# Attention softmax sums: the key-tile pair additions on GpSimd as two operations of 1024 columns a step in place of four of 512

### Which function is being tuned?

```python
# x (4,1024,512), ctx (4,1024,512), mask (4,1024); 16 heads of 32
Q = proj(layernorm(x), Wq, bq); K = proj(ctx, Wk, bk); V = proj(ctx, Wv, bv)
scores = einsum('bhqd,bhkd->bhqk', Q, K) / sqrt(32)
scores = where(mask == 0, -1e9, scores)
attn = softmax(scores, axis=-1)
out = einsum('bhqk,bhkd->bhqd', attn, V)
x = x + tanh(g_xattn[0]) * (out.reshape(...) @ Wo.T + bo)
x = x + tanh(g_ffn[0]) * quantized_ffn(layernorm(x), W1, b1, W2, b2)
```

### Which lines change?

One GpSimd operation now adds the pairs of two heads (heads 0 and 1, then heads 2 and 3). It waits for the exponentials of both, and counts 2 on the semaphore on which the sum product waits. Nothing else is altered.

```diff
             def body(t, u, buf, first, prepare):
-                for i in range(SU):
+                for i in range(0, SU, 2):
                     s, h = divmod(i, GH)
-                    pool.wait_ge(exp_done, SU * (t + 1) + i + 1)
-                    nc.gpsimd.tensor_tensor(pair[:, s % 2, h], prob[:, s % 2, h, 0], prob[:, s % 2, h, 1], ALU.add).then_inc(pair_done, 1)
+                    pool.wait_ge(exp_done, SU * (t + 1) + i + 2)
+                    nc.gpsimd.tensor_tensor(pair[:, s % 2, h:h + 2], prob[:, s % 2, h:h + 2, 0], prob[:, s % 2, h:h + 2, 1],
+                                            ALU.add).then_inc(pair_done, 2)
```

### What does the profiler show before the change?

The page is one execution under the profiler, slowest core; times in us unless marked ns, Lnnn a source line. Parts: engine busy times, 40 slices in busy tenths (PEclk is TensorE's granted clock), DMA queues, the critical chain, the costliest instruction groups (busy, mean ns, idle before and its releaser), DMA issues. The chain is left out here.

```text
span 1496.2 us, 34622 instructions
## 1 busy us (share of the span) xinstructions
PE 1429.0 (96%) x14753; PEld 591.1 (40%) x14753; DVE 1260.6 (84%) x1305; ACT 905.4 (61%) x1068; POOL 904.9 (60%) x696
## 2 busy tenths in 40 slices
PE   7999999879999999999999999999989989998998
PEld 3444444323333333333333333333334434443443
DVE  6877777588898989898989899999937789999896
ACT  4332323236767777777777777777777778772554
POOL 7421111058888888888888888888894649930010
PEclk9999999999999999999999999999999999999999
DMA  9665555660353033303330332130026716551982
GB/s 310 204 218 191 175 194 185 186 169 20 79 149 82 21 86 86 84 22 90 86 76 30 90 87 68 38 89 16 20 75 242 271 57 276 231 197 45 360 326 85
DMA packets 123662, 198.74 MB, mean 133 GB/s; under 512 B 11764, under 2 KB 65012, under 8 KB 121984
## 3 DMA queue, kind: packets, MB, share of 16 engines
q1 hardware_dynamic: 114240, 178.30, 38.7%
q10 hardware_dynamic: 5856, 9.44, 1.9%
q0 software_dynamic: 3424, 8.95, 1.8%
HBM read 120.10 MB, written 68.16 MB: 126 GB/s over the span
## 5 line engine op out<-in xcount | busy, mean ns | idle before, releaser
L778 POOL TENSOR_TENSOR x<-x 128x512 f32<-128x512 f32 x512 | 662.0, 1307 | 138.3 <-ACT x L832 134.3
L867 DVE TENSOR_REDUCE row_max<-ring 128x1 f32<-128x1024 f32 x512 | 610.2, 1215 | 79.7 <-PE ring L677 76.6
L832 ACT ACTIVATE x<-ring 128x1024 f32<-128x1024 f32 x512 | 513.9, 1024 | 227.3 <-PE ring L739 225.7
L701 PE MATMUL o_acc<-x,v 128*32 128x512 f32 x2048 | 264.5, 592 | 3.2 <-ACT x L832 2.3
L739 PE MATMUL ring<-ffn_w_int 128*32 128x512 f16 x2560 | 194.4, 380 | 2.2
L677 PE MATMUL ring<-ffn_w_int 128*32 128x512 f16 x2560 | 194.1, 379 | 0.5
L710 PE MATMUL sum_acc<-x,ones 128*32 128x512 f32 x1024 | 132.3, 592 | 1.4 <-POOL x L778 1.4
L677 PE MATMUL ring<-x 128*32 128x512 f16 x1536 | 119.1, 391 | 12.3 <-DVE row_max L867 8.0
L1303 PE MATMUL hid<-ffn_space,ffn_w_int 128*128 128x512 bf16 x512 | 115.7, 379 | 11.1 <-ACT ffn_space L1335 9.4
L739 PEld LDWEIGHTS ring<-ffn_w_int 128*32 128x32 f16 x2560 | 62.8, 96 | 152.5 <-DVE row_max L867 77.7
L739 PE MATMUL ring<-x 128*32 128x512 f16 x1536 | 115.7, 380 | 2.8 <-DVE row_max L867 1.1
(11 more groups left out here) (216 smaller groups left out, 2133.8 us busy)
## 6 DMA issues: line engine op xcount, KB each, us to landing
scratch_G<-gelu_kept SPq DMA_DIRECT2D x48, 512.0 KB, 2.6
gelu_kept<-scratch_G SPq DMA_DIRECT2D x16, 1024.0 KB, 5.9
x<-in_ctxT SPq DMA_DIRECT2D x8, 1024.0 KB, 7.3
x<-in_x SPq DMA_DIRECT2D x8, 1024.0 KB, 9.1
v<-scratch_V SPq DMA_DIRECT2D x16, 512.0 KB, 8.0
ffn_space<-scratch_G SPq DMA_DIRECT2D x8, 1024.0 KB, 6.9
scratch_V<-x SPq DMA_DIRECT2D x28, 256.0 KB, 3.2
out<-x POOLq DMA_DIRECT2D x7, 1024.0 KB, 5.2
```

Source lines behind the costliest of these rows:

```text
L701: last = nc.tensor.matmul(oacc[h * DK:(h + 1) * DK], v[buf][:, kt, h * DK:(h + 1) * DK], prob[:, s % 2, h, part], tile_position=(0, h * DK ...
L778: nc.gpsimd.tensor_tensor(pair[:, s % 2, h], prob[:, s % 2, h, 0], prob[:, s % 2, h, 1], ALU.add).then_inc(pair_done, 1)
L832: nc.scalar.activation(prob[:, s % 2, h], ring[slot][:], ACT.Exp, scale=SM_SCALE).then_inc(exp_done, 1)
L867: nc.vector.tensor_reduce(mraw[:, i:i + 1], ring[slot][:], AX.XY, ALU.max).then_inc(max_done, 1)
```

### What were the times without the change?

| what | value |
|---|---|
| median of 3 runs | 1502.02 us (1498.84 to 1502.08) |
| the profiled execution | 1498.04 us, span 1496.2 us |
| granted TensorE clock | 0.994 |
| PE busy | 1429.0 us (96%) |
| DVE (VectorE) busy | 1260.6 us (84%) |
| ACT (ScalarE) busy | 905.4 us (61%) |
| POOL (GpSimd) busy | 904.9 us (60%) |

### What happened to the run time?

The edit cost 1.8% of the run time.

| | before | changed |
|---|---|---|
| median | 1501.04 us (1498.84 to 1502.08) | 1526.26 us (1525.08 to 1528.28) |
| profiled span | 1496.2 us | 1526.5 us |
| granted TensorE clock | 0.994 | 0.991 |

Both medians are of four runs (the kernel before had 1502.02 us with three). The changed kernel takes 1.0182 times as long, 95% interval 1.0169 to 1.0196: 25.2 us slower. The two profiled executions lie further apart, 30.3 us by their spans, so what one step or one half loses is read from the traces and the whole loss from the medians.

A forecast was written before the change was run, and what follows sets the result against it. The prediction took TensorE, busy 96% of the span, to bound attention. A split 1.1 us later less 0.3 us from the multiply made 0.8 us per half, about 24 us over 32 halves less the ends: 1524 us, likely 1505 to 1542.

The forecast's parts named there:

- GpSimd's operation holds VectorE's two-input operations until it ends: Attention, VectorE beside GpSimd: VectorE stands still until GpSimd's running operation ends; the low half's split ended 0.28 us after an addition.
- A 1024-column addition takes 2.4 us, estimated from the means of 512 and 2048 columns: GpSimd's pair addition: 2.4 us for 1024 columns, estimated from 1307 ns for 512 and 4540 ns for 2048.
- The first split ends 1.1 us later, and TensorE with it: VectorE's first low-half split would end near 721.8, 1.1 us later; two maxima behind it and TensorE's next score unit move equally.
- The normalising multiply falls between two additions and gives back about 0.3 us: VectorE's normalising multiply would end up to 0.6 us sooner, between two additions; TensorE gets back about 0.3 us of that.
- The second split waits longer too, but adds nothing: VectorE's second low-half split would wait longer too, but TensorE is already late by then, so nothing was added.
- The later release of the pairs costs nothing: Pairs of heads 2 and 3 finish later at no cost, since the sum product reads them most of a step later.
- Cheaper additions on GpSimd give nothing back: GpSimd has room, idle 138.3 us before its pair additions, so cheaper additions there were credited with no gain.
- Net 0.8 us per half, about 24 us: Attention: the split's 1.1 us against the multiply's 0.3 us, over 32 halves less the ends, about 24 us slower.
- The way to the other side, splits in the gaps between additions: Fewer GpSimd operations shift phases so splits too fall into gaps: about 1493 us; faster by over 0.3% had chance 0.08.

### Why was the prediction right but for one step: GpSimd's operation became longer, and VectorE waits for its end?

The forecast was 1524 us (1505 to 1542), slower; measured were 1526.26 us against 1501.04, 25.2 us slower. The main cause, shown by the runs, is this. Attention runs in halves of a group of four heads. In each half VectorE writes the low part of the attention output (what its f16 high part leaves over) in two operations, the splits, and each reads two inputs in SBUF. The first falls early into GpSimd's addition for heads 0 and 1 and stands until that ends. With additions of 1024 columns it takes 2.25 us in place of 1.09. The row maxima behind it then come later. They empty the ring of three PSUM slots that TensorE writes scores to, and TensorE, which bounds the stage, stands idle 1.20 us. With both splits reading one SBUF input only, and the long additions kept, the kernel took 1486.0 us; short additions under the same edit took 1493.8 us. The whole loss goes with the splits' wait, and without it the long additions are the faster ones.

Point by point:

- *GpSimd's operation holds VectorE's two-input operations until it ends.* Right. A held split ended 0.28 us after the addition, with additions of 1.28 and of 2.38 us alike, and a one-input operation in its place took 407 to 420 ns in all 64 places, under the same semaphore wait. That operation is also of another kind; that the number of inputs decides rests on the multiply, held like the splits with its two inputs, and on a transpose, with one, that took its usual 0.70 us beside an addition. The Trainium skill's page "SBUF — State Buffer", section "Who interferes with whom", states it: a VectorE instruction with two SBUF inputs contends with a GpSimd instruction that reads SBUF, and the second to issue stands until the first is done, while `tensor_reduce` never contends on trn2. By these numbers the trace agrees. In one place, with short additions that start in pairs, a multiply stood through the end of one addition and the whole next one (2.49 us).
- *A 1024-column addition takes 2.4 us, estimated from the means of 512 and 2048 columns.* Right: 2387 ns.
- *The first split ends 1.1 us later, and TensorE with it.* Right in size: the split took 1.16 us longer, and TensorE's unit behind it came 1.37 us late where it had been 0.2 us late.
- *The normalising multiply falls between two additions and gives back about 0.3 us.* Right: it took 0.68 us in place of 1.14. A half took 24.95 us with short additions and one-input splits, where the multiply waits, and 24.69 us with long ones, where it doesn't: 0.26 us. TensorE's unit behind it was 0.25 us late before and not late after.
- *The second split waits longer too, but adds nothing.* This step failed in its first part. The second split took 0.47 us in place of 0.61: the first wait had pushed it, with VectorE's whole sequence, to the end of the next addition. That it adds nothing held, so the miss did not touch the sum: with the one-input operation in its place alone the half stayed at 26.07 us. But where the first split isn't held so long, the second one falls into an addition: with short additions that start in pairs it took 1.55 us in place of 0.61, and the kernel 1513.7 us.
- *The later release of the pairs costs nothing.* Right. Short additions with the changed kernel's waits and one-input splits took 1487.7 us, as the long additions with these splits (1486.0), and TensorE's sum product waited 0.9 us for GpSimd in the whole changed kernel.
- *Cheaper additions on GpSimd give nothing back.* Right. These two runs differ in the length and number of the additions alone, and their times can't be told apart.
- *Net 0.8 us per half, about 24 us.* A half went from 25.17 to 26.07 us, 0.90 us, and 28 regular halves make 25.2 us. The splits cost a half 0.22 us before (25.17 - 24.95, one-input splits) and 1.38 us after (26.07 - 24.69), as the late starts on TensorE of 0.2 and 1.37 us show too, and the multiply's 0.26 us went away; 1.38 - 0.22 - 0.26 = 0.90. The prediction had the 0.90 as 0.8, and 30 halves in place of 28. Its sum, added to the 1502 us that it had as the time before, gives 1526 us; the 1524 that it names is 2 us less than its own terms.
- *The way to the other side, splits in the gaps between additions.* It was not this kernel's order. Issued one maximum later, the first split took 0.54 us, but the second rose to 1.44, and the kernel took 1510.2 us. Whether some place for both keeps the time under the kernel before was not tried.

### What carries over to other kernels?

Before merging operations of GpSimd, look in VectorE's timeline for operations with two SBUF inputs whose end follows the end of a GpSimd operation by a constant: all but one of those seen here waited for at most one whole GpSimd operation, and the longest split grew with it, from 1570 to 2689 ns, though GpSimd is idle 40% of the time. What such a wait costs depends on where it falls and on how much the ring of PSUM slots behind it covers: here the splits' 0.9 us of waits (1.09 + 0.61 less 2 x 0.41) cost a half 0.2 us, and the 1.9 us of the changed kernel (2.25 + 0.47 less 2 x 0.41) cost 1.4. An edit that takes the second input away tells in one run what the waits are worth.

### What did the runs show of the hardware?

- VectorE gets its turn between two GpSimd operations that are ready back to back: with four short additions in a row, 5.18 us, the first split fell into the first of them and took 1.09 us, not the time to the end of the row. In one case it didn't: a multiply of 2.49 us stood through the next short addition too.
- A waiting operation counts as busy in the profile: the same split of 256 columns is listed at 469 to 2689 ns. Its least value or the median of a one-input form (409 ns) is what the work takes; the rest is the wait.
- GpSimd's f32 addition is nearly linear in its columns: 1307, 2387 and 4540 ns for 512, 1024 and 2048 (the first with VectorE's turns in it, the last from another addition of the program), so merging two of 512 gives back about 0.2 us.
